# A four-layer graph network on one core: VectorE's steps of different groups interleaved, and a copy of x moved to the next phase

**Profiler page.** The page is one execution under the profiler, slowest core; times in us unless marked ns, Lnnn a source line. Parts: engine busy times, 40 slices in busy tenths (PEclk is TensorE's granted clock), DMA queues, the critical chain, the costliest instruction groups (busy, mean ns, idle before and its releaser), DMA issues. The chain is left out here.

```text
span 7177.2 us, 137799 instructions
## 1 busy us (share of the span) xinstructions
PE 4745.5 (66%) x23123; PEld 3425.1 (48%) x23124; DVE 3431.4 (48%) x11963; ACT 2987.9 (42%) x6277; POOL 3080.8 (43%) x3244
## 2 busy tenths in 40 slices
PE   4555555577657776565549999967776166566667
PEld 1133333366546655444437777645555144444445
DVE  7854444333237665465433333235554144455546
ACT  7933333155435544344333333335544034334335
POOL 0024444345554454444543344433454645545541
PEclk9878888688879888677669999989997577777778
DMA  2213333122224444455544444446665344444444
GB/s 75 75 54 90 100 89 91 50 72 78 73 78 140 137 129 121 135 175 168 153 120 127 133 137 134 124 131 195 200 189 174 89 118 138 133 129 138 137 130 140
DMA packets 1060999, 879.23 MB, mean 123 GB/s; under 512 B 134328, under 2 KB 866000, under 8 KB 1060924
## 3 DMA queue, kind: packets, MB, share of 16 engines
q1 hardware_dynamic: 932348, 646.21, 30.3%
q0 software_dynamic: 100352, 180.83, 10.3%
q10 hardware_dynamic: 28224, 51.39, 2.0%
HBM read 491.13 MB, written 412.40 MB: 126 GB/s over the span
## 5 line engine op out<-in xcount | busy, mean ns | idle before, releaser
L987 PE MATMUL banks<-M,OH 128*128 x9408 | 1608.4, 319 | 582.6 <-issue 411.9
L987 PEld LDWEIGHTS banks<-M,OH 128*128 128x128 f32 x9408 | 1485.2, 227 | 823.1 <-issue 767.8
L575 POOL DMA_INDIRECT M<-table_a,six x1176 | 1114.0, 947 | 1130.8 <-PE banks L987 627.2
L664 ACT ACTIVATE AG<-banks x1176 | 635.6, 590 | 1394.4 <-remote 950.3
L575 POOL DMA_INDIRECT M<-table_b,six x784 | 796.7, 1016 | 909.0 <-PE banks L987 610.8
L685 ACT ACTIVATE HO<-H,BI,SC 128x128 f32 (+1 forms) x1176 | 486.1, 482 | 657.3 <-DVE BI L1347 370.1
L570 POOL DMA_INDIRECT edges_by_block<-pack,pos_i x392 | 375.9, 959 | 889.8 <-DVE pos_i L1197 779.7
L905 PE MATMUL banks<-ident,HO 128*128 128x128 f32 x2352 | 428.3, 312 | 327.0 <-issue 162.7
L575 POOL DMA_INDIRECT M<-table_pairs,six x392 | 391.2, 998 | 587.3 <-DVE ES L1428 467.2
L1307 DVE TENSOR_TENSOR OH<-banks,dstrel 128x1024 f32<-128x1024 f32 x392 | 478.9, 1223 | 190.8 <-remote 154.3
L664 ACT ACTIVATE HT<-banks 128x512 f32<-128x512 f32 x686 | 408.9, 596 | 367.2 <-remote 252.4
(11 more groups left out here) (269 smaller groups left out, 8118.6 us busy)
## 6 DMA issues: line engine op xcount, KB each, us to landing
XB<-state SPq DMA_DIRECT2D x392, 256.0 KB
table_a<-T SPq DMA_DIRECT2D x784, 64.0 KB
state<-T SPq DMA_DIRECT2D x196, 256.0 KB
state<-H SPq DMA_DIRECT2D x196, 256.0 KB
h_turned<-HT ACTq DMA_DIRECT2D x196, 256.0 KB
table_pairs<-T SPq DMA_DIRECT2D x392, 128.0 KB
M<-messages SPq DMA_DIRECT2D x98, 512.0 KB
XB<-in_x SPq DMA_DIRECT2D x390, 128.0 KB
```

Source lines behind the costliest of these rows:

```text
L575: nc.gpsimd.indirect_dma_start(out=M[:, slot, :], out_offset=None, in_=table, in_offset=bass.IndirectOffsetOnAxis(ap=idx, axis=0)).then_in ...
L664: return nc.scalar.activation(dst_, src_, ACT.Copy)
L987: last = mm(banks[:, ds(sums_at[k], P)], OH[:, b * US + k, :], source[:, ds(rows_at[k], P)], start=False, stop=False, skip_group_check=True)
```

**Old kernel.**

- median of 3 runs: 7150.22 us (7136.92 to 7172.17)
- profiled execution, its own time: 7179.02 us
- its span: 7177.2 us
- busy: TensorE, VectorE, ScalarE, GpSimd: 4745.5, 3431.4, 2987.9, 3080.8 us

**Computes.**

```python
h = relu(layernorm(x)); x = x + L0(h, src, dst)   # two graph convolutions, normed by degrees
h = relu(layernorm(x)); x = x + L1(h, src, dst)   # concat(x, mean of neighbours) @ W.T + b
h = relu(layernorm(x)); x = x + L2(h, src, dst)   # two SAGE layers, hidden width 256
h = relu(layernorm(x)); x = x + L3(h, src, dst, edge_weight)  # messages with gelu, update with gelu, layernorm
def agg(h): return segment_sum(h[src], dst, num_segments=50000)
```

**Patch.** The lists of VectorE, ScalarE, TensorE and SyncE get other orders and lags in phases 2, 3 and 5. On VectorE a step that needs the step before it (`summed_rows`, `stats`, `variances`; `roots`, `offsets`) now has a step of another group between. SyncE issues some stores one step later, and in phases 2 and 3 stands a load in another place of its list. The copy of x to `x_by_rank` (four transfers a group, read in phase 2) leaves the ranking stage and stands behind the table stores of phase 1.

```diff
-            def by_rank(i, b):
-                g = 2 * i + b
-                for j, r in enumerate(spots(g)):
...
-                    sp.dma_start(q(x_rank[g])[:, j, :], a["x"][ds(r, P), :]).then_inc(sx[b], 16)
-
-            staggered(sp, [(1, rows_for(s_ho)), (4, store0), (4, by_rank)])
+            staggered(sp, [(1, rows_for(s_ho)), (4, store0)])
...
-            staggered(sp, [(0, placed(1, tabs[1], T1, (s_t1, "t1"), st))])
+            def placed1(i, b):
+                g = 2 * i + b
+                sp.wait_ge(s_t1, g + (at(1, "t1") + 1))
+                stand(sp)
+                to = spots(g)
+                for j, r in enumerate(to):
+                    sp.dma_start(tabs[1][ds(r, P), :], q(T1[:, b, :])[:, j, :]).then_inc(st[b], 16)
+                for j, r in enumerate(to):
...
+                    sp.dma_start(q(x_rank[g])[:, j, :], a["x"][ds(r, P), :]).then_inc(sx[b], 16)
+
+            staggered(sp, [(1, placed1)])
...
-            staggered(sp, [(1, load2), (5, placed(2, tabs[0], T1, (s_t1, "t1"), st)), (5, whole_rows(2, states[2], T2, (s_t2, "t2"), sv))])
+            staggered(sp, [(6, placed(2, tabs[0], T1, (s_t1, "t1"), st)), (6, whole_rows(2, states[2], T2, (s_t2, "t2"), sv)), (1, load2)])
...
-            staggered(sp, [(3, placed(3, tabs[1], HO, (s_ho, "ho"), st)), (0, loaded(3, states[2], XB, (s_row, "row"), in_)),
+            staggered(sp, [(0, loaded(3, states[2], XB, (s_row, "row"), in_)), (4, placed(3, tabs[1], HO, (s_ho, "ho"), st)),
                            (2, whole_rows(3, states[3], H, (s_var, "var"), sv))])
...
-            staggered(sp, [(0, loaded(5, states[4], XB, (s_row, "row"), in_)), (1, whole_rows(5, states[5], H, (s_var, "var"), sv)),
-                           (3, placed5)])
+            staggered(sp, [(0, loaded(5, states[4], XB, (s_row, "row"), in_)), (2, whole_rows(5, states[5], H, (s_var, "var"), sv)),
+                           (4, placed5)])
...
-            staggered(act, [(4, normed(2, None)), (1, sums(1)), (4, turned(2)), (5, product(2)), (3, deviations(2, (s_pre, at(2, "pre"))))])
+            staggered(act, [(4, normed(2, None)), (5, product(2)), (1, sums(1)), (3, deviations(2, (s_pre, at(2, "pre")))), (4, turned(2))])
...
-            staggered(act, [(1, sums(2)), (3, deviations(3, (s_pre, at(3, "pre")))), (5, turned(3)), (3, normed(3, None)), (5, turned_stored(3, h3_d))])
+            staggered(act, [(1, sums(2)), (6, turned_stored(3, h3_d)), (3, deviations(3, (s_pre, at(3, "pre")))), (5, turned(3)), (4, normed(3, None))])
...
-            staggered(act, [(4, normed(5, None)), (1, sums(4)), (5, product(5)), (4, turned(5)), (3, deviations(5, (s_pre, at(5, "pre")))), (4, turned_stored(5, h5_d))])
+            staggered(act, [(4, normed(5, None)), (5, product(5)), (1, sums(4)), (3, deviations(5, (s_pre, at(5, "pre")))), (4, turned(5)), (4, turned_stored(5, h5_d))])
...
-            staggered(pe, [(0, walk(2)), (4, turn_rows(3, HO))])
+            staggered(pe, [(5, turn_rows(3, HO)), (0, walk(2))])
...
-                    chain.after(marks["roots"])
+                    chain.after(chain.made(0 if isinstance(i, int) else later))
...
-            staggered(dve, [(5, roots), (5, offsets), (4, summed_rows), (4, stats), (4, variances), (0, onehots(1)), (3, biased),
+            staggered(dve, [(5, roots), (4, summed_rows), (5, offsets), (1, onehots(1)), (4, stats), (3, biased), (4, variances),
                             (6, added(2, lambda i, b: [q(Z4(i, b))], sv, "sv"))], chain, 3)
...
-            staggered(dve, [(4, summed_rows), (4, stats), (4, variances), (0, onehots(2)), (3, biased), (4, roots), (4, offsets)], chain, 3)
+            staggered(dve, [(4, summed_rows), (1, onehots(2)), (4, stats), (5, offsets), (4, variances), (3, biased), (4, roots)], chain, 3)
...
-            staggered(dve, [(5, roots), (5, offsets), (4, summed_rows), (4, stats), (4, variances), (0, onehots(4)),
-                            (6, added(5, lambda i, b: [four(be1bc)], st, "st"))], chain, 2)
+            staggered(dve, [(5, roots), (5, offsets), (4, summed_rows), (0, onehots(4)), (4, stats),
+                            (6, added(5, lambda i, b: [four(be1bc)], st, "st")), (4, variances)], chain, 2)
```

More of the change, by code:

```diff
@@ L450, in kept @@
                     sp.wait_ge(sems[k], turns(d + 1, what))
-            staggered(sp, [(0, placed(1, tabs[1], T1, (s_t1, "t1"), st))])
+            def placed1(i, b):
[6 more added lines that the diff above has]
+                for j, r in enumerate(to):
+                    if isinstance(g, int) and g == GROUPS - 1 and j >= 2:
+                        part = slice((j - 2) * (REST // 2), (j - 1) * (REST // 2))
+                        sp.dma_start(q(x_rank[g])[part, 2, :], rest(2)[part]).then_inc(sx[b], 16)
+                        continue
+                    r = nc.s_assert_within(r, 0, (FULL - 1) * P, skip_runtime_bounds_check_because="the last two ranks are the last two blocks")
+                    sp.dma_start(q(x_rank[g])[:, j, :], a["x"][ds(r, P), :]).then_inc(sx[b], 16)
+            staggered(sp, [(1, placed1)])
             for k in range(2):
@@ L1331, in _, with walked @@
             staggered(dve, [(0, onehots(0)), (2, pre1)])
-            def walked(d, col, bias):
+            def walked(d, col, bias, later=0):
                 marks = {}
@@ L1342, in roots @@
                     need(dve, s_ho, g + (at(d, "ho") - 1))
-                    marks["roots"] = chain.mark(v.reciprocal(SC[:, b, :], SD[:, b, :]))
+                    chain.mark(v.reciprocal(SC[:, b, :], SD[:, b, :]))
                 def offsets(i, b):
-                    chain.after(marks["roots"])
+                    chain.after(chain.made(0 if isinstance(i, int) else later))
                     v.scalar_tensor_tensor(BI[:, b, :], MV[:, b, :, 0], -1.0, SC[:, b, :], ALU.mult, ALU.mult).then_inc(s_pre, 1)
@@ L1393, in _ @@
             roots, offsets, biased, summed_rows, stats, variances = walked(2, ndr, b2_p)
-            staggered(dve, [(5, roots), (5, offsets), (4, summed_rows), (4, stats), (4, variances), (0, onehots(1)), (3, biased),
+            staggered(dve, [(5, roots), (4, summed_rows), (5, offsets), (1, onehots(1)), (4, stats), (3, biased), (4, variances),
                             (6, added(2, lambda i, b: [q(Z4(i, b))], sv, "sv"))], chain, 3)
             settled(dve, 2)
-            roots, offsets, biased, summed_rows, stats, variances = walked(3, rdr, lb_p)
-            staggered(dve, [(4, summed_rows), (4, stats), (4, variances), (0, onehots(2)), (3, biased), (4, roots), (4, offsets)], chain, 3)
+            roots, offsets, biased, summed_rows, stats, variances = walked(3, rdr, lb_p, 1)
+            staggered(dve, [(4, summed_rows), (1, onehots(2)), (4, stats), (5, offsets), (4, variances), (3, biased), (4, roots)], chain, 3)
             settled(dve, 3)
```

**Effect.** Run time went up by 0.99%.

| | before | after |
|---|---|---|
| median of 10 runs | 7165.46 us (7136.92 to 7172.55) | 7234.51 us (7207.56 to 7255.09) |
| ratio to before, 95% interval | 1 | 1.0099 (1.0078 to 1.012) |
| profiled execution, its span | 7179.02, 7177.2 us | 7222.43, 7220.7 us |

The account below looks back on a forecast made before the run. It took no engine as full, each phase a loop of waits with late XB loads longest. From 7150 us it took 170 (ranking), added 30 (phase 1), took 180 (loads) and 20 (gaps): 6810 us, between 6600 and 7010.

Parts of the forecast that it names:

- The copies' leaving the ranking: Ranking stage: without the four copies, loads start some 3 us earlier in 98 groups, 292 us; 170 us gain counted.
- Their coming to phase 1: Phase 1: the four copies behind the table stores slow the gathers a little through doubled DMA traffic; 30 us charged.
- 180 from loads: Phases 2, 3 and 5: a third of VectorE's 542 us of waits for XB saved, 180 us.
- 20 from gaps: Phases 2, 3 and 5: gaps before dependent steps, 137.3 us at H, shrink; 20 us gain counted.
- Where nothing waits for SyncE until the phase ends: Phase 1: copies issued behind the table stores delay no engine before the phase ends, despite 2.98 us of SyncE a group.
- the term that was put at 2.98 us: Phase 1: SyncE's time to issue the four copies of a group, taken as the same 2.98 us as in the ranking.
- the late load: Ranking stage: SyncE issues loads of x behind the four copies, so ScalarE waited 297.8 of 650 us for rows.

**Why the prediction was wrong.**

It forecast 6810 us, faster by 5%; the kernel became 1% slower. Its sum had three parts, and each came out worse than counted. The copies' leaving the ranking was to gain 170 us; the stage got 44 us shorter. Their coming to phase 1 was to cost 30 us; it cost 118 us. The new lists of phases 2, 3 and 5 were to gain 200 us (180 from loads, 20 from gaps); the three phases together got 25 us shorter in the traces, and with the lists alone the time did not fall. The first and the third miss weigh most in the distance from 6810 us; the second turned a small gain into a loss: with one transfer a group in place of four the time was 0.9963 of before.

**The main cause of the loss: SyncE's list in phase 1, the fixed order in which it issues, became the slowest thing in the loop.** The changed kernel issues four table stores and four copies of x there for each group. SyncE issued the stores of a group every 8.0 us, against 7.0 us before, and no longer waited, where it had waited 2.1 us a group for ScalarE's copy into `T1` before. The stores come late, `T1`'s two buffers come back late, and ScalarE stood 158.8 us of 620 us before its copy into `T1`, a wait that was not there before. Phase 1 grew by 118 us. That it is the number of issues was shown by runs: with the old lists and the copies in phase 1 the kernel took 1.0075 of its time before, and phase 1 826.6 us; with one transfer of the same bytes a group in the same place 0.9963, and 721.4 us; on another chip with four copies of an eighth of the bytes 1.0107, and 830.1 us, and with four in the order of the blocks 1.011, and 837.9 us.

**"Where nothing waits for SyncE until the phase ends" was the step that failed.** The prediction took SyncE's time in phase 1 as free and charged 30 us for traffic. SyncE's list has two ends: nothing reads the table until the next phase, but the buffer that a store reads is written again two groups later, and the writer waits for the store to land. The copies cost phase 1 118 us, four times the charge, and for another reason: the traffic cost little, since with one transfer the DMA engines moved 111 GB/s against 100 with four, and phase 1 was within 13 us of the 708.6 us that it took on the same chip without copies.

The trace before showed how little room there was: SyncE stood about 2.1 us of each group waiting in phase 1, and the four copies, 2.98 us in the ranking, do not fit into that. They also took longer than there: in phase 1 their median was 4.3 us, so the term that was put at 2.98 us was too small as well.

**The ranking: the late load was real, its worth was not 170 us.** ScalarE's 297.8 us of waiting for rows of x vanished, as forecast, and ScalarE waited 362 us at a later step instead. The stage gave back 44 us in the two traces. On another chip, where the kernel with the new lists alone began phase 1 at 1336.0 us, three runs without the copies in the ranking began it at 1265.4, 1279.7 and 1290.4 us: 46 to 71 us, for the same ranking code. By the waits of the trace, the late load was mostly covered by the sorting by rank beside it: VectorE waited at its rank step for 326 us before and 301 us after. What sets the pace of that ring of VectorE, TensorE and GpSimd stays open; no run was spent on it.

**Phases 2, 3 and 5: taking away a wait is not taking away its time.** The prediction counted a third of 542 us of VectorE's waits for XB, 180 us, and 20 us for gaps. In phase 5 the new lists did remove the wait, 248.2 us, and the phase took 926.3 us instead of 924.1. VectorE waits elsewhere there: 208 us at the one-hots against 45 us before, of which 92.4 us were for TensorE, and 53.0 us for ScalarE's copy into T against 9.8. In phases 2 and 3 the new lists hardly took the wait for the load away: 105.0 us stayed of 117.9, and 160.4 of 175.9. Of the three phases only phase 3 became shorter in the traces, by 38 us on one chip and 30 to 35 us on another. With the lists alone the time was 1.0017 of before (0.9993 to 1.0041): no gain that can be measured. That VectorE's waits for loads were mostly slack, covered by TensorE and the loop behind it, is the reading of the trace; which engine bounds phase 5 was not isolated.

Busy times of phase 5 (stretch, length, TensorE, weight loads, VectorE, ScalarE, GpSimd with counts, granted clock, DMA share, GB/s), before and after:

```profile
4800.00:5450.00 650.00, 461.67 (x2412) 365.25 (x2411) 355.43 (x1288) 318.91 (x724) 289.20 (x313) 0.91 0.65 193
```

```profile
4840.00:5490.00 650.00, 490.97 (x2417) 401.53 (x2415) 360.41 (x1288) 328.43 (x723) 287.53 (x311) 0.83 0.64 191
```

The instruction counts, VectorE's x1288 in both, say that the two kernels went at the same pace. TensorE took 29 us more for the same matmuls, at a mean granted clock of 0.83 of full speed against 0.91 (1.2 GHz for a larger part of the time, 2.4 GHz for the rest). It is so in every trace: over the whole of phase 5 the granted clock was 0.84 in the two kernels with the old lists and 0.79 or 0.80 in the six with the new ones, and TensorE was busy 576 and 577 us against 601 to 609 us. How much of the lists' gain that took was not tried.

The Trainium skill, page "DMA: Bandwidth & Descriptors", section "Issuing engines are not separate DMA queues", says that issuing from several engines at once saves only the sequencer's time to start a transfer, "which is usually small relative to the DMA itself". Here that small time was the limit: four copies of an eighth of the bytes gained nothing (phase 1 830.1 us), and one issue in place of four did (721.4 us). Issued by ScalarE instead of SyncE, the one transfer left phase 1 at 717.0 us. The measurement decides for this kernel.

**What to carry to other kernels.**

Before work moves to "an idle queue", read how long its issuer waits in the stage it goes to, and add up the issues of a whole group: here 2.1 us of waiting a group could not take four more issues of 4.3 us. Look also for the wait behind a store, where the producer needs the buffer back. If the bytes must move, move them in fewer transfers: one in place of four turned a loss of 118 us in that phase into one of 13 us. (That run copied x in the order of the blocks, so phase 2 added other rows; the order by rank takes a transfer for each block of 128 rows as the kernel is written.)

Taking away a wait for a late load is a gain only if the loop has nothing else as long: the wait of 248.2 us in phase 5 went away and the phase kept its length.

**What was unexpected of the hardware.**

SyncE's instructions took longer while GpSimd issued gathers one after another. In the run with one transfer a group, GpSimd's and SyncE's timelines in the same stretch:

```profile
1599.78 0.95 POOL L579 DMA_INDIRECT M<-table_a,six  x1 [1.83 <-remote]
...
1607.29 0.94 POOL L579 DMA_INDIRECT M<-table_a,six  x1 [0.30 <-issue]
1608.53 0.95 POOL L579 DMA_INDIRECT M<-table_a,six  x1 [0.31 <-issue]
1612.65 0.96 POOL L579 DMA_INDIRECT M<-table_a,six  x1 [3.17 <-PE banks L991]
```

```profile
1601.85 7.84 SPq L448 DMA_DIRECT2D table_b<-T  x4
1611.15 0.60 SPq L454 DMA_DIRECT2D x_by_rank<-in_x  x1
1612.95 2.46 SPq L448 DMA_DIRECT2D table_b<-T  x4
```

Four stores took 7.84 us under eight gathers in a row, and 2.46 us soon after a pause. Counted over the instruction records of the changed kernel from 1420 to 1950 us, SyncE's register and branch instructions took 0.04 us on average where no gather had started in the last 5 us, and 0.28 us where four had; in the eight traces of this case it is 0.04 us against 0.27 to 0.38 us. That would stretch SyncE's list most when the gathers run best. Why they meet was not tried, and the link is one of time in the trace, not of an experiment.
